# Splitting normalised rows into 16-bit halves when they are made, and loading the expert stage's slots with the transposing DMA

**Profiler page.** The page is one execution under the profiler, slowest core; times in us unless marked ns, Lnnn a source line. Parts: engine busy times, 40 slices in busy tenths (PEclk is TensorE's granted clock), DMA queues, the critical chain, the costliest instruction groups (busy, mean ns, idle before and its releaser), DMA issues. The chain is left out here.

```text
span 734.2 us, 18114 instructions
## 1 busy us (share of the span) xinstructions
PE 653.7 (89%) x4788; PEld 470.8 (64%) x4789; DVE 503.4 (69%) x1517; ACT 322.8 (44%) x599; POOL 287.4 (39%) x363
## 2 busy tenths in 40 slices
PE   1599899999898999999916999999999999999991
PEld 1267566666565667777716777777777777776760
DVE  4957677676676777667662777776777667776771
ACT  3646566665564653333302443343334333443331
POOL 3564354444354441111120244344344434343443
PEclk9889999999999999999967999999999999999997
DMA  8457678677576674646143233332233323332332
GB/s 288 159 179 275 235 243 273 208 271 255 198 260 246 205 279 148 217 156 206 47 156 78 38 69 54 64 72 51 57 72 72 62 46 72 72 68 44 71 43 29
DMA packets 53386, 103.49 MB, mean 141 GB/s; under 512 B 5421, under 2 KB 45675, under 8 KB 50155
## 3 DMA queue, kind: packets, MB, share of 16 engines
q1 hardware_dynamic: 40058, 84.71, 35.3%
q0 software_dynamic: 12064, 17.18, 12.3%
q10 hardware_dynamic: 1232, 1.20, 0.5%
HBM read 80.36 MB, written 22.71 MB: 140 GB/s over the span
## 5 line engine op out<-in xcount | busy, mean ns | idle before, releaser
L794 PE MATMUL acc<-hid,adjT 128*128 128x512 f16 x676 | 233.6, 386 | 9.2 <-POOL hid L483 9.2
L796 PE MATMUL acc<-hid,adjT 128*128 128x256 f16 x676 | 186.8, 276 | 0.0
L1117 PE MATMUL tp<-adj_in,w1s 128*128 128x256 f16 (+1 forms) x1488 | 160.2, 265 | 2.7 <-issue 2.1
L1132 PE MATMUL acc<-w2s,hid 128*128 x456 | 149.9, 379 | 2.2 <-issue 1.2
L1117 PEld LDWEIGHTS tp<-adj_in,w1s 128*128 x1488 | 137.4, 98 | 21.9 <-issue 4.8
L416 ACT ACTIVATE adjT<-tp 128x640 f16<-128x640 f32 (+1 forms) x156 | 97.7, 627 | 89.3 <-PE tp L779 82.0
L653 DVE SCALAR_TENSOR_TENSOR adjT<-tp,adjT 128x640 f16<-128x640 f32 (+1 forms) x156 | 112.9, 729 | 33.3 <-ACT adjT L416 32.3
L779 PE MATMUL tp<-ident,adj_in 128*128 128x128 f32 x676 | 105.4, 284 | 31.5 <-DVE adjT L653 20.0
L980 POOL DMA_INDIRECT out_dram<-adj_in,zi x62 | 96.8, 1560 | 91.4 <-ACT adj_in L932 78.2
L1134 PE MATMUL acc<-w2s,hid 128*128 x456 | 124.3, 273 | 0.0
L779 PEld LDWEIGHTS tp<-ident,adj_in 128*128 128x128 f32 x676 | 79.8, 145 | 59.3 <-DVE adjT L653 29.1
(11 more groups left out here) (132 smaller groups left out, 628.8 us busy)
## 6 DMA issues: line engine op xcount, KB each, us to landing
adj_in<-in_adj_dram SPq DMA_DIRECT2D x24, 1663.5 KB, 9.4
wst<-in_L_ffn_W_dram SPq DMA_DIRECT2D x32, 512.0 KB
adj_in<-x_rows SPq DMA_DIRECT2D x31, 260.0 KB, 3.3
hid<-in_L_ffn_b_dram SPq DMA_DIRECT2D x31, 128.0 KB
out_dram<-xin SPq DMA_DIRECT2D x26, 128.0 KB, 3.5
xin<-in_x_dram SPq DMA_DIRECT2D x25, 128.0 KB
x_rows<-padrow POOLq DMA_DIRECT2D x7, 260.0 KB, 3.9
adj_in<-in_adj_dram SPq DMA_DIRECT2D x1, 1455.6 KB, 8.0
```

The lines of the kernel that those rows point to most:

```text
L794: nc.tensor.matmul(acc[s][:, :, :], adjT[:, g % NBUF, 0, b * P:(b + 1) * P], hid[:, blk, :, :], start=(blk == 0), stop=False, skip_group_c ...
L796: last = nc.tensor.matmul(acc[s][:, 1, :], adjT[:, g % NBUF, 1, b * P:(b + 1) * P], hid[:, blk, 0, :], start=False, stop=(blk == NT - 1), ...
L1117: last = nc.tensor.matmul(h_ps[c // 2][:, c % 2, slots], w, xT[:, s, xv, k, slots], start=(k == 0 and n == 0), stop=(k == KD - 1 and n == 2))
L1132: nc.tensor.matmul(acc[h][:, :, :], hsp[:, s, 0, c, at], w, start=(c == 0), stop=False, skip_group_check=True)
```

**Old kernel.**

| what | value |
|---|---|
| time, median of 3 runs | 734.65 us |
| span of the profiled execution | 734.2 us, granted TensorE clock 0.965 of full speed |
| PE busy | 653.7 us (89%) |
| DVE, ACT, POOL busy | 503.4, 322.8, 287.4 us |
| PE busy from 160 to 325 us (first stage) | 156.0 of 165 us |
| PE busy from 540 to 725 us (second stage) | 176.4 of 185 us, clock 1.00 |
| busy share of the DMA engines from 540 to 725 us | 0.33 |
| load of 256 rows from `x_rows` (31 times, 260 KB) | median 3.3 us from issue to landing |
| the same range: DVE, ACT, POOL busy | 131.1, 70.6, 80.3 of 185 us |

**Task.**

```python
x = x + adj @ (layernorm(x) * W)            # x: 3327 x 256, adj: 3327 x 3327, float32
n = layernorm(x)
scores = n @ Wg + bg                        # 8 experts, the best 2 are used
topk_scores, topk_idx = top_k(scores, 2)
weights = softmax(topk_scores)
h = relu(n @ W1[e] + b1[e])                 # 256 -> 1024, for every expert e
y = h @ W2[e] + b2[e]                       # 1024 -> 256
x = x + sum over the 2 chosen experts of weights * y
```

**Change tried.** The normalised row goes to a buffer `xn` of its own. ScalarE copies it as float16 into the first half of the row's 256 words (`split_row`), GpSimd writes the float16 rest into the second half (`rest_of_row`), and the scatter takes the row from there, as before in 260 words. The normalising scale carries the factor S_X, and Wg is divided by it. In the expert stage `turn`, `x_hi`, `x_lo` and `copy_meta` are gone: `load_rows_of` issues a transposing DMA of 256 rows by 512 float16 words from `x_rows` into `xT`, and a small plain DMA for the last four words of each row. `up` waits for the transposing DMA. Padding blocks are copied from a padding block in DRAM instead of from SBUF; some small tables move into other buffers.

```diff
@@ pad
+            eng.wait_ge(spare_st, 16 * (TILES - LEAST + 1))
             for e in experts:
                 r0 = eng.value_load(padat[0:1, e:e + 1], min_val=0, max_val=SPARE - S)
-                eng.dma_start(x_rows[bass.ds(r0, S), :].rearrange("(h p) w -> p h w", p=P), padrow[:, :, :]) \
+                eng.dma_start(x_rows[bass.ds(r0, S), :], x_rows[SPARE:SPARE + S, :]) \
                     .then_inc(pad_st, 16)
@@ first stage, ScalarE
                             if g == 3 and not (isinstance(i, int) and i == 0):
                                 root(i - 1, 1 - s)
+                            if g == 4 and not (isinstance(i, int) and i == 0):
+                                split_row(i - 1, 1 - s, r if s else r - 1)
...
+                def split_row(i, s, turn):
+                    act.wait_ge(norm2, i + 1)
+                    need(act, sent[s], 32 * turn)
+                    nc.scalar.activation(row16[:, s, 0, :], xn[:, s, :], ACT.Copy).then_inc(row_hi, 1)
@@ first stage, GpSimd
                         if not (isinstance(i, int) and i < 2):
                             dispatch(i - 2, s)
+                        if not (isinstance(i, int) and i < 1):
+                            rest_of_row(i - 1, 1 - s)
+
+                def rest_of_row(i, s):
+                    pool.wait_ge(row_hi, i + 1)
+                    nc.gpsimd.tensor_tensor(row16[:, s, 1, :], xn[:, s, :], row16[:, s, 0, :], ALU.subtract) \
+                        .then_inc(row_lo, 1)
@@ first stage, VectorE: normalise
                     need(dve, sent[s], 32 * turn)
-                    nc.vector.tensor_scalar(row[:, s, 0:D], xin[:, s, :], mv[:, 0:1], rstd[:, :], ALU.subtract,
+                    nc.vector.tensor_scalar(xn[:, s, :], xin[:, s, :], mv[:, 0:1], rstd[:, :], ALU.subtract,
                                             ALU.mult).then_inc(norm2, 1)
@@ expert stage, SyncE: load_rows_of
-                    need(sp, xT_done, t - 1)
-                    need(sp, meta_rdy, t - 1)
+                    need(sp, h_done, KB * (t - 1))
+                    need(sp, sexp_rdy, t - 1)
+                    need(sp, zi_rdy, t - 1)
+                    need(sp, high_rdy, t - 1)
                     r0 = sp.value_load(base_i[0:1, bass.ds(t, 1)], min_val=0, max_val=XROWS - TOPK - S)
                     if isinstance(t, int) and t == 0:
                         sp.wait_ge(pad_st, 16 * E)
-                    sp.dma_start(xr[:, s, :, :], x_rows[bass.ds(r0, S), :].rearrange("(h p) w -> p h w", p=P)) \
-                        .then_inc(xr_ld[s], 16)
+                    sp.dma_start_transpose(xT[:, s, :, :, :].rearrange("p v k n -> p (v k) n"),
+                                           x_halves[bass.ds(r0, S), 0:2 * D]).then_inc(xT_ld[s], 16)
+                    sp.dma_start(meta[:, s, :, :], x_rows[bass.ds(r0, S), D:XW].rearrange("(h p) w -> p h w", p=P)) \
+                        .then_inc(meta_ld[s], 16)
@@ expert stage, TensorE
-                    pe.wait_ge(xT_lo, t + 1)
+                    pe.wait_ge(xT_ld[s], 16 * (q + 1))
                     for c in range(KH):
...
                 def body(t, s, q, have):
-                    with have(t + 2) as u:
-                        turn(u, s, q + 1)
                     v = load_code(t)
                     with have(t + 1) as u:
-                        up(u, 1 - s, load_code(u))
+                        up(u, 1 - s, q + s, load_code(u))
```

More of the change, by code:

```diff
@@ L94, in gnn_moe @@
         row = sb("row", [P, 2, XW], f32)
-        padrow = sb("padrow", [P, NH, XW], f32)
+        xn = sb("xn", [P, 2, D], f32)
+        padrow = w1s[:, E - 1].rearrange("p a k h -> p (a k h)").bitcast(f32)[:, 0:NH * XW] \
+            .rearrange("p (h w) -> p h w", h=NH)
         x1T = sb("x1T", [P, KD, P], f32)
@@ L108, in gnn_moe @@
         rstd = sb("rstd", [P, 1], f32)
-        iota_i = sb("iota_i", [P, TILES], i32)
+        iota_i = x1T[:, 0, 0:TILES].bitcast(i32)
         iota_e = sb("iota_e", [P, E], f32)
@@ L112, in gnn_moe @@
         region = sb("region", [P, E], f32)
-        tok_i = sb("tok_i", [P, NT], i32)
+        tok_i = x1T[:, 1, 0:NT].bitcast(i32)
         tok = sb("tok", [P, NT], f32)
@@ L163, in gnn_moe @@
         x1_st = [sem(f"x1_st{i}") for i in range(2)]
-        x1a, x1b, st2, mv2, sd2, rstd2, norm2, tok_rdy = [
-            sem(s) for s in ("x1a", "x1b", "st2", "mv2", "sd2", "rstd2", "norm2", "tok_rdy")]
+        x1a, x1b, st2, mv2, sd2, rstd2, norm2, tok_rdy, wg_rdy, row_hi, row_lo = [
+            sem(s) for s in ("x1a", "x1b", "st2", "mv2", "sd2", "rstd2", "norm2", "tok_rdy", "wg_rdy", "row_hi",
+                             "row_lo")]
+        row16 = row[:, :, 0:D].bitcast(f16).rearrange("p s (v d) -> p s v d", v=2)
+        x_halves = x_rows.bitcast(f16)
         nT_done, nT_rdy, gate_done = sem("nT_done"), sem("nT_rdy"), sem("gate_done")
@@ L241, in gnn_moe @@
         yrow = pool_t[:, 0:2 * NH * D].rearrange("p (s h d) -> p s h d", s=2, h=NH)
-        xr = pool_t[:, 1024:1024 + 2 * NH * XW].rearrange("p (s h w) -> p s h w", s=2, h=NH)
         h32 = pool_t[:, 3584:3584 + KB * 2 * S].rearrange("p (a c n) -> p a c n", a=KB, c=2)
@@ L255, in gnn_moe @@
         KT = -(-N // S)
[L256 to L262, removed]
+        thr, one_e, filled, cum = (wrow[:, a:a + n] for a, n in ((192, KT), (208, E), (216, E), (224, E)))
+        e_f = wrow[:, 0:TILES]
+        e_i = wrow[:, 64:64 + TILES].bitcast(i32)
+        base_i = wrow[:, 128:128 + TILES].bitcast(i32)
         used_i = pool_w[:, 1920:1921].bitcast(i32)
@@ L266, in gnn_moe @@
         half_at, ends = (pool_w[:, 896 + 64 * i:896 + 64 * i + TILES] for i in range(2))
-        padat = sb("padat", [P, E], i32)
+        padat = wrow[:, 232:232 + E].bitcast(i32)
         sexp = pool_w[:, 1792:1800].rearrange("p (s h c) -> p s h c", s=2, h=NH)
@@ L276, in gnn_moe @@
             sem(s) for s in ("total_done", "tstep", "pads_known", "b1_done", "b1_rdy", "pad_st")]
-        xr_ld = [sem(f"xr_ld{i}") for i in range(2)]
+        xT_ld = [sem(f"xT_ld{i}") for i in range(2)]
+        meta_ld = [sem(f"meta_ld{i}") for i in range(2)]
         b2_ld = [sem(f"b2_ld{i}") for i in range(2)]
-        xT_done, xT_hi, xT_lo, h_done, h32_rdy, h_hi, h_lo, y_done, ya_rdy, yb_rdy, y_rdy, z_st = [
-            sem(s) for s in ("xT_done", "xT_hi", "xT_lo", "h_done", "h32_rdy", "h_hi", "h_lo", "y_done", "ya_rdy",
+        h_done, h32_rdy, h_hi, h_lo, y_done, ya_rdy, yb_rdy, y_rdy, z_st = [
+            sem(s) for s in ("h_done", "h32_rdy", "h_hi", "h_lo", "y_done", "ya_rdy",
                              "yb_rdy", "y_rdy", "z_st")]
-        meta_rdy = sem("meta_rdy")
         sexp_rdy, ssum_rdy, srec_rdy, high_rdy, zi_rdy, wd_rdy, wf_rdy, wn_rdy, wt_rdy = [
@@ L426, in root @@
                     act.wait_ge(mv2, i + 1)
-                    nc.scalar.activation(sd[:, :], mv[:, 1:2], ACT.Sqrt, bias=epsc[:, :]).then_inc(sd2, 1)
+                    nc.scalar.activation(sd[:, :], mv[:, 1:2], ACT.Sqrt, bias=epsc[:, :],
+                                         scale=1.0 / S_X ** 2).then_inc(sd2, 1)
+                def split_row(i, s, turn):
+                    act.wait_ge(norm2, i + 1)
+                    need(act, sent[s], 32 * turn)
+                    nc.scalar.activation(row16[:, s, 0, :], xn[:, s, :], ACT.Copy).then_inc(row_hi, 1)
                 def gate_in(i):
@@ L437, in split @@
                     unit = 4 * e + u
+                    if isinstance(u, int) and u == 0:
+                        act.wait_ge(spare_st, 16 * (TILES - LEAST + 1))
                     act.wait_ge(w_ld[u % 2], 32 * e + 16 * (u // 2) + 16)
@@ L447, in _ @@
                 root(NT - 1, 1)
+                split_row(NT - 1, 1, PAIRS - 1)
                 gate_in(NT - 1)
@@ L462, in _ @@
                                         base=0, pattern=[[-1, P]], channel_multiplier=1).then_inc(ident_rdy, 1)
-                nc.gpsimd.memset(epsc[:, :], EPS)
+                nc.gpsimd.memset(epsc[:, :], EPS / S_X ** 2)
                 nc.gpsimd.memset(before[:, :], 0.0)
@@ L528, in body @@
                             dispatch(i - 2, s)
+                        if not (isinstance(i, int) and i < 1):
[4 more added lines that the diff above has]
+                        .then_inc(row_lo, 1)
                 def dispatch(i, s):
+                    pool.wait_ge(row_lo, i + 1)
                     pool.wait_ge(pos_rdy, i + 1)
@@ L540, in _ @@
                 dispatch(NT - 2, 0)
+                rest_of_row(NT - 1, 1)
                 dispatch(NT - 1, 1)
@@ L666, in body @@
                                 dve.wait_ge(const_ld, 48)
+                                nc.vector.tensor_scalar(wgs[:, :, :], wgs[:, :, :], 1.0 / S_X, None, ALU.mult) \
+                                    .then_inc(wg_rdy, 1)
                             if g == 3 and not first:
@@ L804, in turn_norm @@
                     for k in range(KD):
```

(42 more changed lines are left out.)

**Predicted.** TensorE's back-to-back matmuls were taken to bound the expert stage. 734.65 - 13.6 - 2 + 2 gave about 721 us, stated as 722, range 713 to 748, with chances 0.70 faster, 0.08 within 0.5%, 0.22 slower.

**Outcome.** New time over old: 1.028, so slower.

The changed kernel takes 757.63 us (median, 756.45 to 757.85) against 735.65 us (733.42 to 737.64) for the kernel before, measured side by side: ratio 1.028, 95% interval 1.0244 to 1.0316. It is 22 us slower.

What follows compares the result with a forecast made beforehand.

Steps and rivals of the forecast that it cites:

- The turns leave TensorE's chain, 31 x 0.44 = 13.6 us: Expert stage: each tile's four turns, 0.44 us in TensorE's chain of waits, go; 31 tiles give back 13.6 us.
- The transposing DMA may need more than a tile's period: Expert stage: a transposing load of 13.2 us against a 10.87 us period adds 72 us, kernel about 807 us.
- 2 us of gain where the expert stage starts, on the path load, turn, split, first product: Expert stage's start: about 3 us of turning and splitting go, a slower transposing load takes some back; 2 us gained.
- 2 us of loss in the first stage: First stage: a ScalarE copy and a GpSimd subtraction are added per tile; part of the delay reaches TensorE, 2 us lost.
- The copy stands ahead of a weight split, so the scatter moves later: First stage: ScalarE's copy moves the scatter and VectorE's wait behind it later by about 0.4 us in each of 16 tiles.

**Why the prediction was wrong.**

The main cause: GpSimd's new subtraction of the row's float16 rest stands where VectorE marks the chosen experts with small operations on SBUF, and the two engines exclude each other there. Two kinds of the marking operations, 0.16 and 0.17 us in the mean before, rise to 0.54 and 0.57 us, because the marking slides into GpSimd's next weight subtraction: in 15 of the 16 passes (one pass per row tile) in which weights are split, one marking operation takes 1.97 to 2.85 us and ends with that subtraction. VectorE's adj split comes late, and TensorE's wait for it rises from 15.3 to 40.2 us. Adding nothing but such a subtraction to the kernel before lengthened its first stage by 31.7 us and took it to 772.0 us; in the changed kernel the first stage lost 34.0 us.

The prediction was 722 us, 713 to 748; 757.63 us was measured, slower instead of faster. Point by point:

- *The turns leave TensorE's chain, 31 x 0.44 = 13.6 us.* Right: the expert stage went from 337.0 to 323.6 us, 13.4 us, with the tile's period at 10.44 us instead of 10.87.
- *The transposing DMA may need more than a tile's period.* Named as the strongest way to slower, and it did not happen: the first one landed 3.24 us after its issue, and TensorE waited for no load.
- *2 us of gain where the expert stage starts, on the path load, turn, split, first product.* The load was not on the path: in both kernels TensorE first runs 26 matmuls on the identity matrix (`BUSY`), and the work on the loaded rows starts at their end. Before, the load had landed at 392.95 us and the first turn started at 394.09; after, it had landed at 430.81 us and the first product started at 432.51. The size came out near for this other reason: from the first instruction of the expert block to the first product 7.8 us (from 389.40 us) became 5.6 (from 426.94 us), as 3.1 us of turning and splitting went and the 26 matmuls took 0.9 us more (5.3 us at a mean granted clock of 0.53, against 4.4 us at 0.64). But the stretch from the last row statistics to the block, with the padding copies and the end of the first stage, took 3.5 us more; the sum is 1.3 us of loss.
- *2 us of loss in the first stage.* This is the step that failed. The prediction named GpSimd's subtraction as added work but gave it no price, and priced only the delay by ScalarE's copy, "about 0.4 us in each of 16 tiles". The loss was 2.1 us in each of the 16 passes with weights (15.60 against 13.48 us). It left out that a subtraction on GpSimd stops VectorE's small operations on SBUF while it runs. The sign stood in the trace before: VectorE's operations on `place`, which work out where a row goes, took 0.15 us at their shortest and 0.40 us in the mean from 40 to 320 us, and the long ones ended with a weight subtraction.
- *The copy stands ahead of a weight split, so the scatter moves later.* The mechanism is real, and the size was off, because the copy does not merely take 0.4 us: it waits for the normalised row, and so ties the weight split, GpSimd's subtraction, the scatter and the next normalisation into a ring. With GpSimd's subtraction alone left out of the changed kernel the passes with weights still took 14.48 us, 1.0 us more than before, and VectorE waited 48.8 us for the scatter instead of 31.8.

The two causes overlap. Without the subtraction the first stage was 17.8 us shorter than in the changed kernel, without the copy 5.1 us, without both 38.5 us: while GpSimd's hold on the marking sets the pass, the ring has slack (ScalarE waits only 1.2 us for the row over 60 to 290 us, and 45.9 us with the subtraction left out), and when the hold is gone the ring binds. Moving both (the subtraction behind the next pass's first weight subtraction, the copy behind the copy of the turned rows) kept all of the work and gave 725.04 us, ratio 0.9837 (0.9767 to 0.9907): most of the gain of the expert stage, with a first stage that ends 1.4 us later than before. The change was slower for where its two small operations stood.

**What to carry to other kernels.**

Before a small operation goes to an engine with idle time, look at what the other engines do at that moment: GpSimd's 0.7 us, added alone to the kernel before, cost 2 us per pass with weights because VectorE's chain of small SBUF operations ran beside it; in the changed kernel, moved to where VectorE works on PSUM, it cost nothing that could be measured (741.22 us with it, 742.23 us without). An operation in a trace whose mean is several times its shortest, and which ends when another engine's does, is the sign to look for. An operation that waits for a late value also makes everything behind it on its engine wait; put it behind the work that is ready. When taking one cost away gives back only half, take the next one away with it before the theory is dropped.

**What the runs showed of the hardware.**

Operations of VectorE that read PSUM were not held by GpSimd: with the subtraction moved, a residual addition at 203.02 us took 0.41 us and an adj split at 203.80 us 0.68 us inside a weight subtraction that ran from 202.75 to 204.87 us, while the marking operation `both`, with two SBUF inputs, took 1.97 us beside one in the changed kernel. In none of the eight traces did a residual addition take more than 0.43 us from 60 us on, though up to 30 of them lay inside a subtraction. The normalisation, which reads one SBUF tensor of 128 x 256 elements and per-row columns, was held as well: three times in the kernel before, for up to 2.34 us instead of 0.41.

TensorE's granted clock went with its waits: the mean from 60 to 270 us was 0.98 of full speed (2.4 GHz; the lower of its two levels is 1.2 GHz) in the kernel before, 0.93 in the changed one with its waits of 2.6 us per pass, and 0.98 again with both operations moved. This makes the waits cost more than their length: over the 16 passes with weights TensorE stood idle for 15.4 us before and 39.4 us after, and was busy for 200.3 and 210.2 us with the same products. Of the 33.9 us lost there, 24.0 are longer waits, and 9.9 are products that took longer in a stretch with the lower clock.

With the padding copied from DRAM to DRAM instead of from SBUF, 14.3 us went by from the first issue of these copies to the start of the expert block (412.69 to 426.94 us) instead of 11.9 (377.54 to 389.40 us). What part of this is the copies was not tried.
